# Four-block transformer kernel on eight cores: the last normalisation split around GpSimd's power, the output stored by token tile

## The chip, the cores and the metric

One Trainium2 chip, all 8 of its NeuronCores. Each core runs the same program on its own share of the input. The metric is the device time of the slowest core in microseconds (us), from launch to end. The profile below is of one execution, on the core that took longest in it.

## The reference

The input x has 16 sequences of 256 tokens with 128 features. Four blocks follow, each with a normalisation ahead of it and another behind it:

```python
x = x + layernorm(attention(layernorm(x)))           # 16 heads
x = x + layernorm(moe_0(layernorm(x)))               # 8 experts, top 2, and a shared one
x = x + layernorm(linear_attention(layernorm(x)))
x = x + layernorm(moe_1(layernorm(x)))               # 16 experts, top 2 in groups, and a shared one
```

with layernorm(v) = (v - mean) / sqrt(var + 1e-5) over the 128 features of a token. The change lies in the last line: the outer layernorm of the last block, its addition to x, and the storing of the result.

## The kernel before, in words

Each core has two sequences, called streams (n = 0, 1). The 256 tokens of a stream are two token tiles (t = 0, 1) of 128 tokens, one token per partition. x, the residual, lies in SBUF as [128 partitions, stream, token tile, 128 features] in fp32. The program is written by engine: TensorE, VectorE (`dve`), ScalarE, GpSimd (`pool`) and SyncE (`sp`) each have a list of calls in an order that is written out by hand, and the engines wait for each other through semaphores. There is no planner. `own` is a counter of VectorE's own finished steps: `own.done(ins, name...)` counts an instruction, `own.after(name...)` waits for the last one counted under that name. The waits are in order: an instruction behind a wait on the same engine waits too.

The blocks are numbered as stages 1 to 4. At the end of stage 4 each stream goes through the same steps:

- ScalarE copies the sum of the experts to SBUF (`make_outT`, line 995), and TensorE turns it back to tokens on partitions, two transposes into one PSUM bank (`transpose_back`, line 523). The bank is called "back"; `branch_of(4, n, t)` is its half for a token tile.
- VectorE takes statistics of each token tile (`stat_rows`, line 1490), mean and variance (`stat_means`, line 1495), and adds epsilon (`stat_vars`, line 1499, which sets `var_ready`).
- GpSimd raises the variance of both tiles to the power -0.5, one instruction of 128x2 (`inverse_stds`, line 1306, which sets `rstd_ready`). It is called the power below.
- VectorE waits for it and writes (branch - mean) * rstd to y, one instruction for each tile (`last_norm`, line 1557), and then adds y to x, one instruction for the stream (`last_add`, line 1567), which counts `x_final`. Its three waits are for the first tile of the norm, for the residual's own shift (`shifted`, done long before) and for the second tile of the norm (line 1566). `branch_taken`, counted by the last reader of the bank, is what frees the bank.
- SyncE waits for `x_final` and stores the stream (line 409), 128 KB in one transfer; at the end it waits for all stores.

On VectorE the two streams are interleaved by hand, as the end of its list shows:

```python
stat_vars(4, 0, "branch")
last_norm(0)
stat_rows(4, 1, "branch")
stat_means(4, 1, "branch")
stat_vars(4, 1, "branch")
last_add(0)
last_norm(1)
last_add(1)
```

GpSimd's last calls are the two powers, in the order of the streams. SyncE's queue before the stores holds the loads of the inputs and weights: x (line 381), the weights of the attention (from line 383, the fifth and sixth load on line 387), and nine chunks of the experts' weights of 576 KB each (line 406), each with waits ahead of it. Elsewhere in the kernel `add_branch` (line 1530) adds a scaled branch to x with one instruction for each tile, `make_y` (line 1510) normalises x with two scalars per token, and `take_shift` (line 1552) takes one scalar per token from x.

Of the kernel before, what the change touches and what calls it, by code (L numbers as in the profile page):

```python
# [23 lines left out]
ALU = mybir.AluOpType  # L24
# [4 lines left out]
P = 128  # L29
STREAMS = 2  # L30
N = 256
TT = N // P
# [47 lines left out]
STAT_NO, Y_NO, BACK_NO, TAKE_NO = {}, {}, {}, {}  # L80
# [89 lines left out]
def build(nc, a, out):  # L170
    with ExitStack() as ctx:  # L171
        def sb(name, shape, dt=F32):
            return ctx.enter_context(nc.sbuf_tensor(name, shape, dt))

        def sem(name):
            return ctx.enter_context(nc.semaphore(name))

        def hi_lo(make, name, shape):
# [3 lines left out]
        x = sb("x", [P, STREAMS, TT, P])  # L182
        y = sb("y", [P, STREAMS, TT, P])
# [4 lines left out]
        mean_var, rstd = ({k: sb(f"{v}_{k}", [P, STREAMS, TT] + w) for k in ("branch", "y")}  # L188
                          for v, w in (("mean_var", [2]), ("rstd", [])))
# [74 lines left out]
        out_stored, x_final = sem("out_stored"), sem("x_final")  # L264
        var_ready, rstd_ready, y_ready = sem("var_ready"), sem("rstd_ready"), sem("y_ready")
# [13 lines left out]
        outT_done, back_done, branch_taken = sem("outT_done"), sem("back_done"), sem("branch_taken")  # L279
# [29 lines left out]
        def chunk_raw(j):  # L309
            return raw[:, j % SLOTS * CHUNK:(j % SLOTS + 1) * CHUNK]  # L310
# [24 lines left out]
        def tile(v, t):  # L335
            return v[:, t * P:(t + 1) * P]
# [7 lines left out]
        def branch_at(stage, n):  # L344
            return at("out", n) if stage == 3 else at("back", stage, n)
# [33 lines left out]
        @block.sync  # L379
        def _(sp):  # L380
            sp.dma_start(x[:, 0, :, :], a["x"][0].rearrange("(t p) d -> p t d", p=P)).then_inc(x_loaded[0], 16)

            sp.dma_start(raw[:, 0:INNER // 2], a["w_qkv"][:, 0:INNER // 2]).then_inc(attn_w_loaded[0], 16)
            sp.dma_start(raw[:, 2 * INNER:3 * INNER], a["w_qkv"][:, 2 * INNER:]).then_inc(attn_w_loaded[1], 16)
            sp.dma_start(x[:, 1, :, :], a["x"][1].rearrange("(t p) d -> p t d", p=P)).then_inc(x_loaded[1], 16)
            for c0 in (INNER // 2, 3 * INNER // 2):
                sp.dma_start(raw[:, c0:c0 + INNER // 2], a["w_qkv"][:, c0:c0 + INNER // 2]).then_inc(attn_w_loaded[2], 16)
            sp.dma_start(raw[:, 3 * INNER:], a["w_out"]).then_inc(attn_w_loaded[3], 16)
            sp.dma_start(small[:, :], a["small"]).then_inc(small_loaded, 16)
            sp.dma_start(const[:, CONST_FIRST:], a["const"][:, CONST_FIRST:]).then_inc(const_rest_loaded, 16)  # L390

            for j in range(CHUNKS0 + CHUNKS1):
                if j < SLOTS:
                    sp.wait_ge(attn_hi_done, (4, 4, 5)[j])
                    sp.wait_ge(qkw_lo_done, 4)
                    if j:
                        sp.wait_ge(vow_lo_done, j)
                else:
                    sp.wait_ge(chunk_hi_done, j - SLOTS + 1)
                    if j - SLOTS < CHUNKS0:  # L400
                        sp.wait_ge(chunk0_lo_done, 3 * (j - SLOTS + 1))
                    else:
                        sp.wait_ge(chunk1_lo_done, 3 * (j - SLOTS - CHUNKS0 + 1))
                src = a["w0"][:, j * CHUNK:(j + 1) * CHUNK] if j < CHUNKS0 else \
                    a["w1"][:, (j - CHUNKS0) * CHUNK:(j - CHUNKS0 + 1) * CHUNK]
                sp.dma_start(chunk_raw(j), src).then_inc(chunk_loaded[j % SLOTS], 16)
            for n in range(STREAMS):
                sp.wait_ge(x_final, n + 1)
                sp.dma_start(out[n].rearrange("(t p) d -> p t d", p=P), x[:, n, :, :]).then_inc(out_stored, 16)
            sp.wait_ge(out_stored, 16 * STREAMS)  # L410

        @block.tensor
        def _(pe):
# [1059 lines left out]
        def _(dve):  # L1473
            own = Steps(dve, dve_step)

            def stat_rows(stage, n, kind):
                if kind == "branch":
                    if stage == 1:
                        dve.wait_ge(branch_taken, TAKE_NO[stage, n] + 1)
                    elif stage == 3:  # L1480
                        dve.wait_ge(lin_out_done, n + 1)
                    else:
                        dve.wait_ge(back_done, BACK_NO[stage, n] + 1)
                elif stage == 0:
                    dve.wait_ge(x_loaded[n], 16)
                else:
                    x_ready(stage, n)
                for t in range(TT):
                    src = x[:, n, t, :] if kind == "y" else branch_of(stage, n, t)
                    own.done(dve.bn_stats(stats[:, n, t, :], src), "rows", stage, n, kind)  # L1490
# [6 lines left out]
            def stat_vars(stage, n, kind):  # L1497
                own.after("means", stage, n, kind)
                dve.tensor_scalar(var_eps[:, n, :], mean_var[kind][:, n, :, 1], EPS, None, ALU.add).then_inc(var_ready, 1)  # L1499
# [19 lines left out]
            def branch_of(stage, n, t):  # L1519
                return y[:, n, t, :] if stage == 1 else tile(branch_at(stage, n), t)  # L1520
# [30 lines left out]
                for t in range(TT):  # L1551
                    own.done(dve.tensor_scalar(x[:, n, t, :], x[:, n, t, :], shift[:, n, t:t + 1], None, ALU.subtract), "shifted", n)

            def last_norm(n):
                dve.wait_ge(rstd_ready, STAT_NO[4, n, "branch"] + 1)
                for t in range(TT):
                    ins = dve.tensor_scalar(y[:, n, t, :], branch_of(4, n, t), mean_var["branch"][:, n, t, 0:1],  # L1557
                                            rstd["branch"][:, n, t:t + 1], ALU.subtract, ALU.mult)
                    if t < TT - 1:
                        own.done(ins, "last", n)  # L1560
                ins.then_inc(branch_taken, 1)

            def last_add(n):
                own.after("last", n)
                own.after("shifted", n)
                dve.wait_ge(branch_taken, TAKE_NO[4, n] + 1)
                dve.tensor_tensor(x[:, n, :, :], x[:, n, :, :], y[:, n, :, :], ALU.add).then_inc(x_final, 1)  # L1567

            def split_qk(half, k):
                c0 = k * INNER + half * INNER // 2  # L1570
# [667 lines left out]
            h_lo_half(27)  # L2238
            stat_means(4, 0, "branch")
            stat_vars(4, 0, "branch")  # L2240
            last_norm(0)
            stat_rows(4, 1, "branch")
            stat_means(4, 1, "branch")
            stat_vars(4, 1, "branch")
            last_add(0)
            last_norm(1)
            last_add(1)


def constants():  # L2250
# [71 lines left out]
```

## Time and profile before

| | |
|---|---|
| time, median of 3 runs | 198.59 us (198.13 to 198.6) |
| time of the profiled execution | 198.95 us |
| its span on the slowest core, core 7 | 197.2 us |
| spans of the 8 cores | 193.7 to 197.2 us |
| busy share of the span: TensorE matmul, VectorE, ScalarE, GpSimd | 86%, 75%, 67%, 57% |
| wait of VectorE for the power in `last_norm` (line 1557) | 1.4 us, 2 times |
| VectorE, `last_norm`, one instruction | 408 ns, 4 in all |
| VectorE, `last_add`, one instruction | 426 ns, 2 in all |
| stores | 2 of 128 KB, 1.9 us from issue to landing |

A span reaches from the first to the last instruction of a core; the time of the execution has some 1.75 us more. The busy shares are means over the whole span, and the parts of the program differ much from each other: near the end TensorE has run out of work. Line numbers are those of the kernel before. In rows from the timeline the first number is the start in us from the span's beginning, the second the time from the start of the first to the end of the last instruction merged in the row (x2 means two), and brackets tell how long the engine was idle just before and who ended that. SPq is SyncE's queue: a row there is the time that the issue of a transfer takes, not the transfer. Rows of traffic by stretch give the stretch, its length, the busy time of PE, PEld, DVE, ACT and POOL (with their instructions), the granted TensorE clock, the mean busy share of the 16 DMA engines, and GB/s.

### The profile page before, as it was taken

Reading aid. Unit: us, or ns where it says so; the run is one execution under the profiler, and the core shown is the slowest. Engines: PE = TensorE matmul, PEld = TensorE weight load, DVE = VectorE, ACT = ScalarE, POOL = GpSimd, SP = SyncE. Lnnn points to the kernel's source line nnn. Section 1 sums busy time; section 2 is a strip of 40 time slices with the busy share of each in tenths; the row PEclk is TensorE's granted clock in tenths of the full one; section 3 lists DMA queues with packets and bytes.
Section 4 is the critical chain, followed back from the end, with each engine's and each line's share of the span. In section 5 each row is a group of like instructions: output and inputs, shape, how many; then the busy total and the mean of one; then the engine's idle time right before and its main releaser. Section 6 shows DMA issues by size and latency. Waiting matters only on the chain. (4 is left out here: it accounts for less than half of the span.)

```text
span 197.2 us, 4115 instructions; the slowest of 8 cores (193.7 to 197.2 us)
## 1 busy us (share of the span) xinstructions
PE 169.4 (86%) x1318; PEld 143.8 (73%) x1318; DVE 148.1 (75%) x444; ACT 132.4 (67%) x339; POOL 111.9 (57%) x148
## 2 busy tenths in 40 slices
PE   0179999999999998999999999997799998775970
PEld 0079877887786885897989999993594987674850
DVE  1278656568556967769998969988778688998973
ACT  2246899999999999999735674750130169984720
POOL 1043464749979996770437698767115145458641
PEclk9999999999999999999999999999999999999996
DMA  5882500300331230312000000000000000000001
GB/s 88 219 313 55 202 7 0 120 3 2 120 125 29 94 120 0 123 38 83 5 0 0 3 0 0 3 0 2 3 0 0 0 3 0 3 0 0 3 2 53
DMA packets 3701, 8.98 MB, mean 46 GB/s; under 512 B 352, under 2 KB 1504, under 8 KB 3680
## 3 DMA queue, kind: packets, MB, share of 16 engines
q1 hardware_dynamic: 3392, 8.39, 14.0%
q10 hardware_dynamic: 288, 0.33, 0.8%
q8 instruction: 11, 0.18, 0.4%
q14 instruction: 10, 0.08, 0.2%
HBM read 8.45 MB, written 0.26 MB: 44 GB/s over the span
## 5 line engine op out<-in xcount | busy, mean ns | idle before, releaser
L1345 POOL TENSOR_TENSOR hw_lo<-h,hw_hi 128x512 fp32r<-128x512 f32 (+1 forms) x28 | 31.4, 1140 | 17.9 <-ACT hw_hi L1022 17.2
L1312 POOL TENSOR_SCALAR probs<-probs,inv_sum 128x256 f32<-128x256 f32 x64 | 29.6, 476 | 12.0 <-DVE inv_sum L1625 11.9
L150 PE MATMUL bank<-yT_hi,up_hi 128*128 128x256 f32 x108 | 31.6, 293 | 0.8 <-DVE x L1530 0.4
L961 ACT ACTIVATE probs<-bank,neg_max 128x256 f32<-128x256 f32 x64 | 31.1, 536 | 1.7 <-DVE neg_max L1620 1.7
L152 PE MATMUL bank<-yT_hi,up_lo 128*128 128x256 f32 x108 | 30.2, 279 | 0.0
L151 PE MATMUL bank<-yT_lo,up_hi 128*128 128x256 f32 x108 | 30.2, 279 | 0.0
L1620 DVE TENSOR_REDUCE neg_max<-bank 128x2 f32<-128x512 f32 x32 | 21.3, 681 | 4.9 <-PE bank L473 4.9
L1022 ACT ACTIVATE hw_hi<-h 128x512 fp32r<-128x512 f32 (+1 forms) x28 | 17.0, 615 | 8.0 <-DVE h L1825 3.3
L150 PEld LDWEIGHTS bank<-yT_hi,up_hi 128*128 128x128 f32 x108 | 20.5, 189 | 1.5 <-DVE x L1530 0.6
L975 ACT ACTIVATE pT<-bank 128x512 f32<-128x512 f32 x32 | 20.2, 662 | 0.4 <-PE bank L492 0.4
L151 PEld LDWEIGHTS bank<-yT_lo,up_hi 128*128 128x128 f32 x108 | 20.4, 189 | 0.0
L152 PEld LDWEIGHTS bank<-yT_hi,up_lo 128*128 128x128 f32 x108 | 20.3, 188 | 0.0
L492 PE MATMUL bank<-const,probs 128*128 128x128 f32 x128 | 19.5, 278 | 0.0
L1825 DVE TENSOR_TENSOR h<-bank,h 128x512 f32<-128x512 f32 x24 | 16.2, 686 | 3.2 <-PE bank L576 2.5
L961 ACT ACTIVATION_READ_ACCUMULATOR probs<-bank,neg_max 128x1 f32 x64 | 17.2, 270 | 0.0
L504 PE MATMUL bank<-pT,values 128*64 128x256 f32 x128 | 16.9, 390 | 0.2 <-issue 0.2
L492 PEld LDWEIGHTS bank<-const,probs 128*128 128x128 f32 x128 | 14.3, 141 | 3.5 <-issue 1.9
L150 PE MATMUL bank<-hw_hi,down_hi 128*128 128x256 f32 x54 | 15.8, 292 | 0.7 <-DVE h L1805 0.3
L1008 ACT ACTIVATE silu<-bank 128x512 f32<-128x512 f32 x18 | 10.7, 594 | 6.8 <-DVE h L1801 5.2
L152 PE MATMUL bank<-hw_hi,down_lo 128*128 128x256 f32 x54 | 15.2, 282 | 0.0
L151 PE MATMUL bank<-hw_lo,down_hi 128*128 128x256 f32 x54 | 15.2, 281 | 0.0
L918 ACT ACTIVATE yT_hi<-bank 128x256 fp32r<-128x256 f32 x8 | 3.1, 390 | 17.0 <-PE bank L448 17.0
(207 smaller groups left out, 505.8 us busy)
## 6 DMA issues: line engine op xcount, KB each, us to landing
raw<-in_w SPq DMA_DIRECT2D x9, 576.0 KB, 3.8
raw<-in_w_qkv SPq DMA_DIRECT2D x3, 256.0 KB, 8.4
raw<-in_w_qkv SPq DMA_DIRECT2D x1, 512.0 KB, 8.5
raw<-in_w_out SPq DMA_DIRECT2D x1, 512.0 KB, 9.3
small<-in_small SPq DMA_DIRECT2D x1, 431.0 KB, 9.7
const<-in_const SPq DMA_DIRECT2D x1, 269.0 KB, 9.4
x<-in_x SPq DMA_DIRECT2D x2, 128.0 KB, 6.5
raw<-in_w_qkv ACTq DMA_DIRECT2D x1, 256.0 KB, 6.0
```

The costliest lines, as they stand in the source:

```text
L150: pe.matmul(out, wh, xh, start=start, stop=False)
L151: pe.matmul(out, wh, xl, start=False, stop=False)
L152: return pe.matmul(out, wl, xh, start=False, stop=stop)
L492: ins = pe.transpose(b[:, j * N + q * P:j * N + (q + 1) * P], probs[:, u % 4, q * N + j * P:q * N + (j + 1) * P], ident)
L504: ins = pe.matmul(b[DH * head:DH * head + DH, 0:N], v, pT[:, (2 * g + head) % 4, j * N:(j + 1) * N], start=(j == 0), stop=(j == 1))
L961: ins = act.activation(probs[:, u % 4, q * N:(q + 1) * N], at("score", u)[:, q * N:(q + 1) * N], ACT.Exp, bias=neg_max[:, u % 4, q:q + 1], ...
L975: act.activation(pT[:, u % 4, :], at("t", u)[:, :], ACT.Copy).then_inc(t_read, 1)
L1022: act.activation(h_w[m % W_RING][0][:, 0:w], h[m % H_RING][:, 0:w], ACT.Copy).then_inc(h_hi_done, 1)
L1312: ins = pool.tensor_scalar(v, v, inv_sum[:, u % 4, q:q + 1], 1.0, ALU.mult, ALU.mult)
L1345: pool.tensor_tensor(h_w[m % W_RING][1][:, cols], h[m % H_RING][:, cols], as32(h_w[m % W_RING][0][:, cols]), ALU.subtract)\
L1620: dve.tensor_reduce(neg_max[:, u % 4, :], at("score", u)[:, :].rearrange("p (q k) -> p q k", q=2), AX, ALU.max, negate=True).then_inc(max_ ...
L1825: dve.tensor_tensor(v, g, v, ALU.mult).then_inc(h_done, 1)
```

## The change

The outer layernorm of the last block is taken apart. `last_centre` writes branch - mean to y and no longer waits for the power; it waits for the means instead, and it frees the bank. `last_add` now runs for each token tile: it waits for the power, then computes x = y * rstd + x in one instruction. `x_final` counts token tiles in place of streams, and SyncE stores each token tile by itself, 64 KB. In VectorE's list the centring stands where the norm stood in each stream; the two additions of stream 0 stand where its one addition stood, and GpSimd's list is the same.

```diff
--- before.py
+++ after.py
@@ -405,9 +405,10 @@
                     a["w1"][:, (j - CHUNKS0) * CHUNK:(j - CHUNKS0 + 1) * CHUNK]
                 sp.dma_start(chunk_raw(j), src).then_inc(chunk_loaded[j % SLOTS], 16)
             for n in range(STREAMS):
-                sp.wait_ge(x_final, n + 1)
-                sp.dma_start(out[n].rearrange("(t p) d -> p t d", p=P), x[:, n, :, :]).then_inc(out_stored, 16)
-            sp.wait_ge(out_stored, 16 * STREAMS)
+                for t in range(TT):
+                    sp.wait_ge(x_final, n * TT + t + 1)
+                    sp.dma_start(out[n, t * P:(t + 1) * P], x[:, n, t, :]).then_inc(out_stored, 16)
+            sp.wait_ge(out_stored, 16 * STREAMS * TT)
 
         @block.tensor
         def _(pe):
@@ -1551,20 +1552,22 @@
                 for t in range(TT):
                     own.done(dve.tensor_scalar(x[:, n, t, :], x[:, n, t, :], shift[:, n, t:t + 1], None, ALU.subtract), "shifted", n)
 
-            def last_norm(n):
+            def last_centre(n):
+                own.after("means", 4, n, "branch")
+                for t in range(TT):
+                    ins = dve.tensor_scalar(y[:, n, t, :], branch_of(4, n, t), mean_var["branch"][:, n, t, 0:1], None, ALU.subtract)
+                    if t < TT - 1:
+                        own.done(ins, "centred", n)
+                ins.then_inc(branch_taken, 1)
+
+            def last_add(n, t):
                 dve.wait_ge(rstd_ready, STAT_NO[4, n, "branch"] + 1)
-                for t in range(TT):
-                    ins = dve.tensor_scalar(y[:, n, t, :], branch_of(4, n, t), mean_var["branch"][:, n, t, 0:1],
-                                            rstd["branch"][:, n, t:t + 1], ALU.subtract, ALU.mult)
-                    if t < TT - 1:
-                        own.done(ins, "last", n)
-                ins.then_inc(branch_taken, 1)
-
-            def last_add(n):
-                own.after("last", n)
                 own.after("shifted", n)
-                dve.wait_ge(branch_taken, TAKE_NO[4, n] + 1)
-                dve.tensor_tensor(x[:, n, :, :], x[:, n, :, :], y[:, n, :, :], ALU.add).then_inc(x_final, 1)
+                own.after("centred", n)
+                if t == TT - 1:
+                    dve.wait_ge(branch_taken, TAKE_NO[4, n] + 1)
+                dve.scalar_tensor_tensor(out=x[:, n, t, :], in0=y[:, n, t, :], scalar=rstd["branch"][:, n, t:t + 1],
+                                         in1=x[:, n, t, :], op0=ALU.mult, op1=ALU.add).then_inc(x_final, 1)
 
             def split_qk(half, k):
                 c0 = k * INNER + half * INNER // 2
@@ -2238,13 +2241,15 @@
             h_lo_half(27)
             stat_means(4, 0, "branch")
             stat_vars(4, 0, "branch")
-            last_norm(0)
+            last_centre(0)
             stat_rows(4, 1, "branch")
             stat_means(4, 1, "branch")
             stat_vars(4, 1, "branch")
-            last_add(0)
-            last_norm(1)
-            last_add(1)
+            last_add(0, 0)
+            last_add(0, 1)
+            last_centre(1)
+            last_add(1, 0)
+            last_add(1, 1)
 
 
 def constants():
```

## Rows read from the trace of the kernel before

**Rows 1.** The page's first line: span, instructions and spread of the cores.

```profile
span 197.2 us, 4115 instructions; the slowest of 8 cores (193.7 to 197.2 us)
```

**Rows 2.** The timeline of core 7 from 191.1 us: start us, us, engine, line, operation.

```profile
191.20 0.44 PE L523 MATMUL bank<-const,outT 128*128 128x128 f32 x2 [0.57 <-ACT outT L995]
...
192.48 0.17 DVE L1499 TENSOR_SCALAR var_eps<-mean_var_branch 128x2 f32<-128x2 f32 x1
192.59 0.43 DVE L1567 TENSOR_TENSOR x<-x,y 128x256 f32<-128x256 f32 x1
192.73 0.83 POOL L1306 TENSOR_TENSOR rstd_branch<-var_eps,const 128x2 f32<-128x2 f32 x1 [2.42 <-DVE var_eps L1499]
193.05 2.27 SPq L409 DMA_DIRECT2D out<-x  x2
```

**Rows 3.** The chain of waits, its last steps: start us, us, what.

```profile
193.60 0.74 DVE y L1557 x2
...
194.37 0.05 DVEq L1566
...
194.46 0.42 DVE x L1567
```

**Rows 4.** SyncE: sizes and landing, issues (ns; timeline), second chunk's landing, traffic by stretch.

```profile
raw<-in_w SPq DMA_DIRECT2D x9, 576.0 KB, 3.8
out<-x SPq DMA_DIRECT2D x2, 128.0 KB, 1.9
...
L409 SPq DMA_DIRECT2D out<-x x2: 395/397/399, 193.0 to 194.9; - x2
...
2.67 3.00 SPq L387 DMA_DIRECT2D raw<-in_w_qkv  x2
17.59 0.33 SPq L406 DMA_DIRECT2D raw<-in_w  x1
18.03 0.36 SPq L406 DMA_DIRECT2D raw<-in_w  x1
...
DMA to landing us min/median/max: 4.9/4.9/4.9
...
195.50:196.00 0.50, 0.00 (x0) 0.00 (x0) 0.00 (x0) 0.00 (x0) 0.00 (x0) 0.50 0.30 90
196.00:196.20 0.20, 0.00 (x0) 0.00 (x0) 0.00 (x0) 0.00 (x0) 0.00 (x0) 0.50 1.06 305
196.20:196.40 0.20, 0.00 (x0) 0.00 (x0) 0.00 (x0) 0.00 (x0) 0.00 (x0) 0.50 0.44 126
```

**Rows 5.** The timeline of GpSimd, the power of stream 0 in stage 4.

```profile
189.62 0.70 POOL L1306 TENSOR_TENSOR rstd_branch<-var_eps,const 128x2 f32<-128x2 f32 x1 [0.72 <-DVE var_eps L1499]
```

**Rows 6.** VectorE: a group by shape (busy us, mean ns), then pairs on the timeline.

```profile
L1530 DVE SCALAR_TENSOR_TENSOR x<-y,rstd_branch,x 128x128 f32<-128x128 f32 x4 | 1.2, 348 | 0.2 <-POOL rstd_branch L1306 0.2
...
64.17 0.61 DVE L1530 SCALAR_TENSOR_TENSOR x<-y,rstd_branch,x 128x128 f32<-128x128 f32 x2 [0.23 <-POOL rstd_branch L1306]
...
162.93 0.59 DVE L1510 TENSOR_SCALAR y<-x,mean_var_y,rstd_y 128x128 f32<-128x128 f32 x2
...
164.14 0.48 DVE L1552 TENSOR_SCALAR x<-x,shift 128x128 f32<-128x128 f32 x2
```

**Rows 7.** The timeline of VectorE and GpSimd around three other powers.

```profile
149.23 0.69 DVE L1877 TENSOR_TENSOR kv<-kw,qkvr 128x512 f32<-128x512 f32 x1
149.40 1.06 POOL L1306 TENSOR_TENSOR rstd_branch<-var_eps,const 128x2 f32<-128x2 f32 x1 [0.86 <-DVE var_eps L1499]
...
152.49 1.29 DVE L1887 TENSOR_TENSOR qs<-bank,qg 128x512 f32<-128x512 f32 x2
152.66 0.69 POOL L1306 TENSOR_TENSOR rstd_y<-var_eps,const 128x2 f32<-128x2 f32 x1 [1.17 <-DVE var_eps L1499]
...
162.05 0.18 DVE L1759 TENSOR_TENSOR quad<-four 128x32 f32<-128x32 f32 x1
162.07 0.72 POOL L1306 TENSOR_TENSOR rstd_y<-var_eps,const 128x2 f32<-128x2 f32 x1 [0.95 <-DVE var_eps L1499]
```

## The prediction

> **What bounds the kernel now.** I began with the spans of the cores: the slowest, core 7, has 197.2 us [rows 1] and the execution took 198.95 us, so 1.75 us lie around the span. The change touches nothing ahead of the last branch, so of the other 190 us I needed only the point at which they hand over: the two transposes of stream 1 start at 191.20 and end at 191.64 [rows 2], and from there on TensorE and ScalarE have no work. Next I read the chain of waits from its end [rows 3] beside the timeline of the same microseconds [rows 2]. The reader is to see one strict sequence on stream 1. Its var_eps starts at 192.48 and takes 0.17 (to 192.65); GpSimd's power starts at 192.73 and takes 0.83 (to 193.56); VectorE's pair of `last_norm` starts at 193.60 (0.74, to 194.34); the wait of line 1566 and the addition follow, 194.46 to 194.88. Beside the power VectorE does only the addition of stream 0, 192.59 to 193.02, and then stands still for 0.58 us.
>
> Behind it the stores remain. SyncE's two issues reach from 193.05 over 2.27 us [rows 2], each takes 0.397 us [rows 4], so the second starts at 193.05 + 2.27 - 0.40 = 194.92, 0.04 after the addition. A store of 128 KB lands 1.9 us after its issue [rows 4], here at 196.82; the remaining 0.4 us to 197.2 are the end of the program. The end is thus set by power, then norm, then addition, then store.
>
> **Part 1: the order on VectorE at the end.** Removed for each stream: a norm pair that waited for the power, and one 128x256 addition. Added: a centring pair (bank minus mean) that doesn't wait, and a pair of scale-and-add.
>
> For stream 0 the centring moves ahead of the end of power 0, which takes 0.70 us from 189.62 [rows 5]; all of it is over before stream 1's transposes arrive at 191.64, so it is costed at nothing. That cover is 1.3 us deep (191.64 - 189.62 - 0.70). If it were gone, the pair's 0.6 us would count.
>
> For stream 1 the new sequence on VectorE is worked out from 192.59, where the old addition of stream 0 started.
> - The scale-and-add pair of stream 0: the same form (y, scalar, x, all 128x128 in SBUF) took 0.61 as a pair and 348 ns each [rows 6]. So 192.59 to 193.20, 0.18 longer than the 0.43 it replaces.
> - Independent instructions overlap by 0.06 (var_eps ends at 192.65, the next starts at 192.59) [rows 2], so the centring pair starts at 193.14. Bounds: 0.48, a pair with one scalar from SBUF [rows 6], and 0.74, the old pair with two scalars from PSUM [rows 3]. A pair with two scalars from SBUF took 0.59 [rows 6]; the second scalar is thus worth 0.11, and I take 0.74 - 0.11 = 0.63: to 193.77.
> - The power of stream 1 now runs beside two-input work of VectorE for longer. In the trace a power takes 0.69 or 0.70 alone [rows 5] or beside an operation that reads one input from PSUM (152.49 and 152.66), but 1.06 beside a 128x512 product with both inputs in SBUF (149.23 to 149.92): it ends at 150.46, 0.54 after that product [rows 7]. Power 1 of this kernel ends 193.56, also 0.54 after the old addition's end at 193.02 [rows 2]. So the new pair should push it to 193.20 + 0.54 = 193.74. Lower bound 193.43 (0.70, undisturbed): beside 128x32 operations with both inputs in SBUF, 0.18 each, a power took 0.72, so it can slip in between short ones [rows 7]. Upper bound: the centring blocks it too, to 193.88 (with 0.74), and it ends at 194.42. I take 193.74, the row that fits twice.
> - The Trainium skill, "SBUF — State Buffer", section "Who interferes with whom", says that a VectorE instruction with two SBUF inputs contends with a GpSimd instruction that reads SBUF, and that one with at most one SBUF input outside the two-port modes doesn't. The rows above agree on both halves; by this rule the pair of scale-and-adds holds the power back and the centring from PSUM doesn't.
> - VectorE saw the old power 0.04 after its end (193.56 to 193.60), here 193.78; a separate wait costs 0.05 [rows 3], and `last_add` has three or four. The centring allows a start from 193.71. I take 193.80 for the first scale-and-add of stream 1, so it ends at 194.15, the second at 194.41. The waits of the second lie beside the first; the centring of its tile is long done. The last arithmetic ends 0.47 earlier than 194.88.
>
> VectorE instructions queued behind the new waits: only these adds, and nobody but SyncE waits for them. PSUM bank 3 or 7 comes free earlier, and nothing takes it again.
>
> **Part 2: four stores in place of two.** SyncE saw the old addition after 0.03 to 0.04 (193.02 to 193.05). The stores of stream 0 can issue at about 192.98 and 193.4 and are off the queue by 193.9, while the first of stream 1 comes due at 194.15 + 0.03 = 194.18. Its issue takes 0.40, to 194.58, though the last tile is ready at 194.41: the queue now is late next. Between two neighbouring loads, with waits in between, SyncE needed 18.03 - 17.59 - 0.33 = 0.11 [rows 4], so the last issue starts at 194.69, 0.23 before the old 194.92. So 0.24 of the 0.47 gained on VectorE is given back to the queue.
>
> The last store carries 64 KB in place of 128. In the old one the packets kept the 16 DMA engines busy for 0.5 x 0.30 + 0.2 x 1.06 + 0.2 x 0.44 = 0.45 us [rows 4]; half is 0.22. From the nearest other row: 576 KB land in 3.8 us, so (3.8 - 1.9) / 448 x 64 = 0.27 less; the other end is nothing, if the fixed part is all that counts. I take 0.22, since it is the same kind of packet.
>
> **Sum.** 0.23 + 0.22 = 0.45 us earlier: span 196.75, and 198.95 - 0.45 = 198.50 for the profiled execution, which lies 0.36 above the median 198.59 of the runs; from the median, 198.14. Best bounds together: power 193.48 (0.54 behind the first add alone), centring 0.48 (start 193.56, 0.24 earlier), no gap on the queue (0.11), landing 0.27 (0.05 more): a gain of 0.85, 197.7. Worst bounds: power at 194.42, start 0.13 later at 194.55 (0.75 later than taken) and no gain in landing (0.22): a loss of 0.52, 199.1. A run of this kernel can tell some 0.3%, 0.6 us, from no change; my gain of 0.45 lies under it.
>
> **Rivals.**
> - *The power slips in and the store shrinks in full.* For it: power 0.72 beside short operations [rows 7]. Against: 0.54 behind the whole operation, twice. 0.7 to 0.85 us, 197.8.
> - *The cover fails.* Either the power is blocked by the centring as well (start 0.75 later: 198.14 + 0.75 = 198.9), or a 64 KB store lands as late as one of 128 KB and the queue eats the remainder (198.4 to 198.6). The change then does what it says and nothing is seen of it. Against the first: the operation that read PSUM didn't disturb a power [rows 7]; for the second: 1.9 us is mostly not transfer.
> - *The store queue stalls, slower.* Two loads issued from 2.67 took 3.00 us together [rows 4], 1.5 us of issue each in place of 0.4. If the last store met that, it would cost 1.10: 198.14 + 1.10 = 199.2. It decides from an issue of 0.40 + 0.45 + 0.60 = 1.45 us. Against it: at 2.67 four loads of 1 MB in all lay ahead; here it is 192 KB, and the two loads of 576 KB from 17.59 issued in 0.33 and 0.36 [rows 4].
> - *The stores follow one another whole, slower.* Four times 1.68 (1.9 - 0.22) from 192.98 end at 199.7, 2.9 after 196.82: 201.5. Against it: the load issued at 18.03 landed 4.9 later, at 22.93, 1.54 after the one of 17.59 (21.39), though one alone takes 3.8 [rows 4]. The Trainium skill, "SBUF — State Buffer", section "The DMA setup-cost knee (why "@ 1 MiB" ≠ asymptote)", speaks against this change: each transfer pays about 2 us that don't shrink with its bytes, so the largest single transfer is the best. By that the four stores would pay it four times; the pair of loads shows that neighbours share it.
>
> **How the numbers follow.** Forecast, a gain of 0.2 to 0.7 around 198.1 (197.9 to 198.4): 0.55, of which 0.10 lies beyond 0.6 us. The larger gain: 0.15. The failing cover, within 0.6 us of before: 0.20. The two slower rivals: 0.08 and 0.02. So faster by over 0.3%: 0.25; within: 0.65; slower: 0.10. The range takes in the larger gain and the failing cover, and leaves out the slower rivals: 197.6 to 198.9, where the runs of before already spread from 198.13 to 198.6.
>
> **What would show each step.** In the new timeline: scale-and-adds of stream 0 as a pair of about 0.6 from just behind var_eps; the centring of stream 1 right behind them, 0.5 to 0.75, with no idle time of VectorE before it; the power of stream 1 0.9 to 1.05 long and ending about 0.54 after the pair; the last scale-and-add 0.45 to 0.5 earlier against stream 1's transposes; the last store's issue directly behind the one before it, and its landing 1.6 to 1.7 after issue. Wrong would be: idle time of VectorE before the last pair with GpSimd as its releaser (power blocked longer), issues of SyncE over 0.4 us, or a landing of 1.9 or more.

## The result, and the profile after

The changed kernel takes 197.77 us in the median of 8 runs (197.32 to 198.01), the kernel before 198.61 in 8 runs beside it (198.13 to 199.2). The ratio is 0.9949, with a 95% interval of 0.9933 to 0.9965: 0.84 us between the medians, 0.7 to 1.3 by the interval. So it is faster by more than 0.3%, where the prediction's likeliest case was a gain of 0.45 us, under that mark. The measured time lies in the stated range. Two later executions, of 213.3 and 215.98 us, met a slower state, with a granted clock of 0.83 to 0.84 on two cores, and are left out of every figure here.

Two profiles of this kernel can't be compared by their spans: the cores of one run alone lie between 192.8 and 195.8 us, by what happens in the first 190 us, which the change doesn't touch. The tail can be compared, from the start of stream 1's last two transposes to the end of the span. Here and below it is taken from the trace without rounding, as the views print spans to 0.1 us alone. On the eight cores it is 5.94 to 5.97 us before and 5.20 to 5.23 after; the means are 5.96 and 5.22, a gain of 0.74. That lies within the interval of the ratio, so nothing besides the tail is needed to explain the result.

The page's first line of the changed kernel, against [rows 1]:

```profile
span 195.8 us, 4123 instructions; the slowest of 8 cores (192.8 to 195.8 us)
```

Its timeline on the slowest core, core 5 (start us, us, engine, line, operation), against [rows 2]; the last two rows are from two stretches of SyncE's timeline, the first with the first issue of stream 1, the second with both:

```profile
188.84 0.60 DVE L1558 TENSOR_SCALAR y<-bank,mean_var_branch 128x128 f32<-128x128 f32 x2
189.01 0.70 POOL L1307 TENSOR_TENSOR rstd_branch<-var_eps,const 128x2 f32<-128x2 f32 x1 [0.72 <-DVE var_eps L1500]
...
190.58 0.44 PE L524 MATMUL bank<-const,outT 128*128 128x128 f32 x2 [0.56 <-ACT outT L996]
191.05 0.50 DVE L1491 BATCH_NORM_STATS2 stats<-bank 128x6 f32<-128x128 f32 x2 [1.61 <-PE bank L524]
191.58 0.25 DVE L1496 BATCH_NORM_AGGREGATE mean_var_branch<-stats 128x2 f32<-128x6 f32 x2
191.86 0.17 DVE L1500 TENSOR_SCALAR var_eps<-mean_var_branch 128x2 f32<-128x2 f32 x1
191.97 0.62 DVE L1569 SCALAR_TENSOR_TENSOR x<-y,rstd_branch,x 128x128 f32<-128x128 f32 x2
192.11 0.76 POOL L1307 TENSOR_TENSOR rstd_branch<-var_eps,const 128x2 f32<-128x2 f32 x1 [2.41 <-DVE var_eps L1500]
192.50 0.60 DVE L1558 TENSOR_SCALAR y<-bank,mean_var_branch 128x128 f32<-128x128 f32 x2
193.02 0.61 DVE L1569 SCALAR_TENSOR_TENSOR x<-y,rstd_branch,x 128x128 f32<-128x128 f32 x2
...
193.40 0.33 SPq L410 DMA_DIRECT2D out<-x  x1
193.40 0.80 SPq L410 DMA_DIRECT2D out<-x  x2
```

The reader sees three pairs of VectorE without a gap from 191.97 to 193.63: scale-and-add of stream 0, centring of stream 1, scale-and-add of stream 1. No bracket stands behind them, so none waited. The power ends at 192.11 + 0.76 = 192.87, before the last pair starts. The last addition ends 3.05 behind the transposes (193.63 - 190.58), where it was 3.69 before. SyncE's last two issues start at 193.40 and end at 194.20. The transfers by line (KB each, us from issue to landing), against [rows 4]:

```profile
out<-x SPq DMA_DIRECT2D x4, 64.0 KB, 1.6
```

The view of the store's line (ns of one issue, least, median, most; first and last start):

```profile
L410 SPq DMA_DIRECT2D out<-x x4: 333/385/428, 192.4 to 193.8; - x4
```

The chain of waits, its last steps, against [rows 3]:

```profile
192.24 0.35 DVE x L1569
192.59 0.35 DVE y L1558 x2
192.94 0.08 issue
193.02 0.02 DVEq L167
193.04 0.15 DVE x L1569
```

GpSimd has left the chain; in its place stands VectorE's own work. The last issue is the longest of the four, 0.43, so it starts at 193.77 (194.20 - 0.43), 3.19 behind the transposes (before: 194.92 - 191.20 = 3.72). Its store lands 1.64 later, where the last store of before took 1.86, both without rounding.

### The profile page after: what moved, and what is told of

It is laid out like the page before. It is cut to its first block and busy times, and to the rows that moved or that the text cites. A ratio compares the mean times of both kernels' runs of the same rounds, so it can differ in the third digit from the quotient of the medians.

```text
span 195.8 us, 4123 instructions; the slowest of 8 cores (192.8 to 195.8 us)
## 1 busy us (share of the span) xinstructions
PE 168.6 (86%) x1318; PEld 143.2 (73%) x1318; DVE 147.9 (76%) x446; ACT 131.8 (67%) x339; POOL 111.9 (57%) x148
## 5 line engine op out<-in xcount | busy, mean ns | idle before, releaser
L962 ACT ACTIVATE probs<-bank,neg_max 128x256 f32<-128x256 f32 x64 | 32.2, 580 | 0.9 <-DVE neg_max L1623 0.9
L976 ACT ACTIVATE pT<-bank 128x512 f32<-128x512 f32 x32 | 21.1, 699 | 0.4 <-PE bank L493 0.4
L962 ACT ACTIVATION_READ_ACCUMULATOR probs<-bank,neg_max 128x1 f32 x64 | 19.9, 314 | 0.0
```

Source lines behind the costliest of these rows:

```text
L962: ins = act.activation(probs[:, u % 4, q * N:(q + 1) * N], at("score", u)[:, q * N:(q + 1) * N], ACT.Exp, bias=neg_max[:, u % 4, q:q + 1], ...
L976: act.activation(pT[:, u % 4, :], at("t", u)[:, :], ACT.Copy).then_inc(t_read, 1)
```

## The experiments

Each kernel is described by the same measures in us: the tail on its eight cores, and as means over them the end of the last addition and the start of the last store's issue, both counted from the transposes, and the length of stream 1's power.

| kernel | tail, 8 cores | last addition | last issue starts | power | ratio to before, 95% |
|---|---|---|---|---|---|
| before | 5.94 to 5.97 | 3.69 | 3.72 | 0.83 | |
| changed | 5.20 to 5.23 | 3.05 | 3.19 | 0.76 | 0.9949, 0.9933 to 0.9965 |
| changed, again | 5.20 to 5.27 | 3.05 | 3.19 | 0.76 | 0.9940, 0.9916 to 0.9964 |
| part 1 alone | 5.31 to 5.33 | 3.05 | 3.08 | 0.76 | 0.9978, 0.9958 to 0.9998 |
| part 2 alone | 5.61 to 5.70 | 3.39 | 3.59 | 0.69 | 0.9980, 0.9961 to 0.9999 |
| early adds | 5.02 to 5.20 | 2.87 | 3.02 | 0.69 | 0.9936, 0.9913 to 0.9960 |
| early adds, two queues | 4.86 to 4.89 | 2.87 | 2.91 | 0.69 | 0.9945, 0.9922 to 0.9968 |
| one long add | 5.52 to 5.59 | 3.19 | 3.51 | 0.69 | one run |
| one long add, waits early | 5.32 to 5.35 | 3.14 | 3.31 | 0.86 | one run |
| centring first | 5.60 to 5.63 | 3.01 | 3.59 | 0.69 | one run |

The tails of a kernel's eight cores agree within 0.09 us, early adds excepted, which is finer than the ratios, whose intervals are some 0.6 to 1 us wide. So the parts are told apart by the tails.

**The changed kernel again.** The same kernel.

> The changed kernel once more, as the measure for the other three on the same chip. Tail, from the start of stream 1's last transposes to the end of the span: 5.2 us, as in its first profile (195.8 - 190.58), where the kernel before had 6.0 (197.2 - 191.20). If the 0.84 us between the medians came from the tail alone, the ratio to the kernel before is about 0.996.

Tail 5.20 to 5.27, ratio 0.994. The first profile stands for the kernel.

**Part 1 alone.** The changed kernel with whole stores:

```diff
-                for t in range(TT):
-                    sp.wait_ge(x_final, n * TT + t + 1)
-                    sp.dma_start(out[n, t * P:(t + 1) * P], x[:, n, t, :]).then_inc(out_stored, 16)
-            sp.wait_ge(out_stored, 16 * STREAMS * TT)
+                sp.wait_ge(x_final, (n + 1) * TT)
+                sp.dma_start(out[n].rearrange("(t p) d -> p t d", p=P), x[:, n, :, :]).then_inc(out_stored, 16)
+            sp.wait_ge(out_stored, 16 * STREAMS)
```

> Part 1 alone: centring and scale-and-add as in the changed kernel, but each stream stored whole, 128 KB. Theory A (the power slips in between the two scale-and-adds of stream 0, VectorE ends 0.63 earlier, the store still lands 1.9 after issue): tail 6.0 - 0.63 = 5.35, ratio to before near 0.997. Theory B (the prediction's sum: VectorE 0.47 earlier): 5.5. Theory C (most of the gain lies in the smaller stores): tail 5.7 or more, ratio 0.9985 or more.

The mean tail is 5.32: 0.64 of the 0.74 us come from part 1 alone, as theory A has it, and not the 0.47 of the prediction's sum. VectorE's timeline on its slowest core:

```profile
192.18 0.61 DVE L1568 SCALAR_TENSOR_TENSOR x<-y,rstd_branch,x 128x128 f32<-128x128 f32 x2
192.71 0.60 DVE L1557 TENSOR_SCALAR y<-bank,mean_var_branch 128x128 f32<-128x128 f32 x2
193.23 0.60 DVE L1568 SCALAR_TENSOR_TENSOR x<-y,rstd_branch,x 128x128 f32<-128x128 f32 x2
```

The view of its store's line:

```profile
L409 SPq DMA_DIRECT2D out<-x x2: 394/396/398, 192.8 to 193.9; - x2
...
DMA to landing us min/median/max: 1.8/1.8/1.8
```

The order on VectorE is the changed kernel's, and the one store of stream 1 issues right behind the addition but lands later.

**Part 2 alone.** The kernel before with this, and with the changed kernel's stores:

```diff
-                dve.wait_ge(branch_taken, TAKE_NO[4, n] + 1)
-                dve.tensor_tensor(x[:, n, :, :], x[:, n, :, :], y[:, n, :, :], ALU.add).then_inc(x_final, 1)
+                for t in range(TT):
+                    if t == TT - 1:
+                        dve.wait_ge(branch_taken, TAKE_NO[4, n] + 1)
+                    dve.tensor_tensor(x[:, n, t, :], x[:, n, t, :], y[:, n, t, :], ALU.add).then_inc(x_final, 1)
```

> Part 2 alone: norm as before, the addition cut into one instruction for each tile, each tile stored by itself. Theory A: the second issue of stream 1 comes some 0.15 later than the one issue of before, since SyncE needs 0.40 for the first, and the 64 KB land 0.3 sooner: tail 5.8 to 5.9, ratio 0.999 (same). Theory C: tail 5.5, ratio 0.9975. The prediction's rival of a stalling queue: issues over 0.4 us, tail above 6.0.

The mean tail is 5.64, a gain of 0.32, between the figures of A and C. The timeline of its slowest core:

```profile
192.33 0.50 DVE L1570 TENSOR_TENSOR x<-x,y 128x128 f32<-128x128 f32 x2
192.50 0.69 POOL L1307 TENSOR_TENSOR rstd_branch<-var_eps,const 128x2 f32<-128x2 f32 x1 [2.40 <-DVE var_eps L1500]
...
193.22 0.73 DVE L1558 TENSOR_SCALAR y<-bank,mean_var_branch,rstd_branch 128x128 f32<-128x128 f32 x2 [0.39 <-POOL rstd_branch L1307]
193.87 0.48 DVE L1570 TENSOR_TENSOR x<-x,y 128x128 f32<-128x128 f32 x2
```

Cutting the addition moved VectorE's end 0.30 earlier (3.69 to 3.39). The power is 0.69 long in place of 0.83, since stream 0's addition now comes in two short pieces (0.14). The first tile's addition doesn't wait for the second tile's norm: it starts 0.08 before that pair ends, where it started 0.13 after (0.21). The pair of additions is 0.48 long in place of 0.43 (0.05 lost). Of these 0.30 the queue takes back 0.17, as the last issue stands behind the one before it and starts at 3.59 in place of 3.72; the other 0.19 of the tail's gain are the earlier landing of the smaller store. No issue was longer than 0.44, so the queue didn't stall. Neither of the first theories came out. A took 0.3 for the landing and had not counted what cutting the addition does on VectorE; C gave the gain to the smaller stores, which by themselves come to almost nothing here (0.19 less 0.17).

**Early adds.** Stream 0's scale-and-adds in VectorE's idle time:

```diff
             last_centre(0)
+            last_add(0, 0)
+            last_add(0, 1)
             stat_rows(4, 1, "branch")
             stat_means(4, 1, "branch")
             stat_vars(4, 1, "branch")
-            last_add(0, 0)
-            last_add(0, 1)
             last_centre(1)
```

> The changed kernel with the two scale-and-adds of stream 0 moved ahead of stream 1's statistics, into VectorE's idle time. Nothing with two SBUF inputs then runs beside the power of stream 1. Theory A (such an operation is what held it): the power takes 0.70 in place of 0.76, VectorE idles until its end, and the last pair starts 0.15 to 0.17 earlier: tail 5.05, ratio some 0.001 under that of the changed kernel. Rival (the power's length doesn't depend on VectorE): power 0.76, tail 5.1. Rival (the centring is what holds it): the power is longer than 0.76 and ends 0.54 after the centring, tail 5.5.

The timeline of its slowest core:

```profile
192.62 0.17 DVE L1500 TENSOR_SCALAR var_eps<-mean_var_branch 128x2 f32<-128x2 f32 x1
192.70 0.60 DVE L1558 TENSOR_SCALAR y<-bank,mean_var_branch 128x128 f32<-128x128 f32 x2
192.87 0.69 POOL L1307 TENSOR_TENSOR rstd_branch<-var_eps,const 128x2 f32<-128x2 f32 x1 [2.41 <-DVE var_eps L1500]
193.60 0.61 DVE L1569 SCALAR_TENSOR_TENSOR x<-y,rstd_branch,x 128x128 f32<-128x128 f32 x2 [0.29 <-POOL rstd_branch L1307]
```

With only the centring beside it the power takes 0.69, and VectorE waits for it again (0.29). The last addition comes 0.18 earlier (3.05 to 2.87), the mean tail is 5.07. That the centring holds the power is refuted.

**Early adds, two queues.** Besides, the last store goes out through ScalarE:

```diff
                 for t in range(TT):
+                    if n * TT + t == STREAMS * TT - 1:
+                        continue
                     sp.wait_ge(x_final, n * TT + t + 1)
...
             make_outT(4, 1)
+            act.wait_ge(x_final, STREAMS * TT)
+            act.dma_start(out[STREAMS - 1, N - P:N], x[:, STREAMS - 1, TT - 1, :]).then_inc(out_stored, 16)
```

> As the kernel with early adds, and the last store is issued by ScalarE, which has no work left, in place of SyncE behind the store before it. Theory A (SyncE's issue of 0.35 to 0.40 is what holds the last store): it issues 0.03 to 0.05 after the last addition, at 2.92 behind the transposes in place of 3.05; tail 5.09 - 0.13 = 4.95, ratio 0.993. Rival (stores from two queues share the DMA engines and land later, or ScalarE's issue is slower): tail 5.1.

The timeline of its slowest core:

```profile
193.37 0.61 DVE L1573 SCALAR_TENSOR_TENSOR x<-y,rstd_branch,x 128x128 f32<-128x128 f32 x2 [0.30 <-POOL rstd_branch L1311]
...
194.02 0.35 ACTq L1296 DMA_DIRECT2D out<-x  x1
```

Its transfers by line (KB each, us to landing):

```profile
out<-x SPq DMA_DIRECT2D x3, 64.0 KB, 1.6
out<-x ACTq DMA_DIRECT2D x1, 64.0 KB, 1.6
```

The addition ends at 193.98 and ScalarE issues at 194.02. Both queues land after 1.6. The mean tail is 4.88, 0.20 less than with early adds alone. The issue came 0.11 earlier (3.02 to 2.91), and from there the store landed after 1.58 in place of 1.67, in the mean of the eight cores. The trace shows two parts of these 0.09: ScalarE's issue takes 0.35 where SyncE's last one takes 0.43, and on two cores of early adds the last store landed after 1.76 and 1.79 where the other six have 1.62 to 1.65. Why those two were late is not shown.

**One long add.** Stream 0's two scale-and-adds as one of 128x256, with a fourth wait in front of it:

```diff
+                if n == 0 and t == 0:
+                    return
                 if t == TT - 1:
                     dve.wait_ge(branch_taken, TAKE_NO[4, n] + 1)
+                if n == 0:
+                    dve.scalar_tensor_tensor(out=x[:, n, :, :], in0=y[:, n, :, :], scalar=rstd["branch"][:, n, t:t + 1],
+                                             in1=x[:, n, :, :], op0=ALU.mult, op1=ALU.add).then_inc(x_final, TT)
+                    return
```

> The changed kernel with the two scale-and-adds of stream 0 made one instruction of 128x256, which leaves out the first tile's own deviation (both tiles are scaled by the second's). Theory A (a power waits for the one operation with two SBUF inputs that runs as it asks for its inputs, and ends 0.54 to 0.55 after it): the operation takes 0.43, the power 0.83 in place of 0.76, as in the kernel before; VectorE then waits for it, last addition at 2.36 + 0.04 + 0.61 = 3.0 behind the transposes. Rival (a scale-and-add holds GpSimd less than a plain addition of two tensors): power 0.76 or less, last addition at 2.87. The prediction's rule (held by the whole of stream 0's work): power 0.83 too, but it said 1.0 for the pair, where 0.76 was seen.

No theory's last addition came (3.19), and the run doesn't tell them apart: the power takes 0.69, but the addition starts only after the power's start. The chain of waits shows why:

```profile
191.67 0.04 DVE var_eps L1500
191.70 0.05 issue
191.75 0.05 DVEq L167
191.80 0.05 issue
191.85 0.05 DVEq L167
191.90 0.05 issue
191.94 0.05 DVEq L1570
191.99 0.04 issue
192.04 0.48 DVE x L1572
```

Four waits ahead of an instruction leave three separate steps in VectorE's queue, 0.05 each with 0.05 between them, though all four conditions were met long before. The addition started 0.37 behind var_eps, and GpSimd's power (191.91) was under way first. The tail is long because both tiles of stream 0 reach the store queue at once. To tell the theories apart, the addition has to start before the power.

**One long add, waits early.** As above, with those four waits ahead of stream 1's statistics:

```diff
             last_centre(0)
+            last_waits(0)
             stat_rows(4, 1, "branch")
```

> As the kernel with one long scale-and-add of 128x256 for stream 0 (both tiles scaled by the second's deviation, so the first tile's own is left out), with the four waits of that instruction, all long met, moved ahead of stream 1's statistics. In the run before, three separate waits of 0.05 us each with 0.05 between them put it 0.37 behind the start of var_eps, and the power was under way first. Without them it should start 0.08 to 0.11 behind, and end about 0.53 behind, when the power (start at 0.24) is 0.29 old. Theory A (a power waits for the one operation with two SBUF inputs that runs as it asks, and ends 0.54 behind it): power 0.81 to 0.85. Rival (a scale-and-add does not hold GpSimd, and the 0.76 of the changed kernel has another cause): 0.70 to 0.76. Had the power been held by all of stream 0's work in the changed kernel, as the prediction had it, it would have been 1.0 there.

The timeline of its slowest core:

```profile
192.28 0.17 DVE L1500 TENSOR_SCALAR var_eps<-mean_var_branch 128x2 f32<-128x2 f32 x1
192.35 0.48 DVE L1579 SCALAR_TENSOR_TENSOR x<-y,rstd_branch,x 128x256 f32<-128x256 f32 x1
192.52 0.86 POOL L1307 TENSOR_TENSOR rstd_branch<-var_eps,const 128x2 f32<-128x2 f32 x1 [2.69 <-DVE var_eps L1500]
```

Now the addition starts 0.07 behind var_eps and ends at 192.83, and the power ends at 193.38, 0.55 later. A scale-and-add that runs as the power starts does hold GpSimd; theory A stands, with one limit. One long add and part 2 alone show that what starts after the power doesn't hold it: there an instruction with two SBUF inputs started 0.12 and 0.04 after the power, and the power took 0.69.

**Centring first.** Stream 1's centring ahead of stream 0's scale-and-adds:

```diff
+            last_centre(1)
             last_add(0, 0)
             last_add(0, 1)
-            last_centre(1)
```

> The changed kernel with stream 1's centring ahead of stream 0's scale-and-adds. The work on VectorE is the same. Theory A on the power: beside the centring, which reads one input and that from PSUM, it takes 0.69 to 0.70. Rival (the centring holds it): 0.9 or more. Theory A on the queue: stream 0's stores become due 0.5 later, so all four issues follow one another, and the last starts at about 2.25 + 3 x 0.46 = 3.6 behind the transposes in place of 3.22, though the last addition ends at 3.05 as before: tail 5.55 to 5.6. Rival (a ready queue issues as the tiles come): tail 5.2.

The timeline of its slowest core:

```profile
192.48 0.60 DVE L1558 TENSOR_SCALAR y<-bank,mean_var_branch 128x128 f32<-128x128 f32 x2
192.65 0.69 POOL L1307 TENSOR_TENSOR rstd_branch<-var_eps,const 128x2 f32<-128x2 f32 x1 [2.40 <-DVE var_eps L1500]
193.00 1.13 DVE L1569 SCALAR_TENSOR_TENSOR x<-y,rstd_branch,x 128x128 f32<-128x128 f32 x4
193.37 1.77 SPq L410 DMA_DIRECT2D out<-x  x4
```

The power is 0.69 beside the centring, and VectorE ends at 3.01, even 0.04 earlier than in the changed kernel. Yet the tail is 5.61: the four issues stand in one row, 1.77 us together, and the last starts 3.59 behind the transposes. The order on VectorE matters less for its own end than for when the first tiles reach the store queue.

**Both once more, on one chip.** The changed kernel and the one with two queues.

> The changed kernel again, beside the version with early adds and two queues on one chip. Ratio to before 0.9945 to 0.996.

> Early adds and two queues again. Its tail behind the last transposes was 4.8 to 4.9 us in place of 5.2. If that is all that differs, its median lies 0.3 to 0.35 us under that of the changed kernel and its ratio 0.0017 lower; if the slowest core's time is set by more than its own tail (the spread of the cores ahead of it), less than 0.15 us is seen.

The changed kernel has 197.78 us and 0.9954 (0.9940 to 0.9969), the version with two queues 197.60 and 0.9929 (0.9911 to 0.9947). The tails are 5.20 to 5.27 and 4.86 to 4.93. Over all runs of both, the means are 197.72 (20 runs) and 197.55 (17): 0.17 apart with a standard error of 0.11. The version's tail is shorter on every core, by 0.34 in the mean, but that its time beats the changed kernel's isn't settled.

## Why the prediction missed

The order of events was as predicted: the centring hides the power, VectorE has no idle time before the last pair, the queue of the stores is late next, and the smaller store lands sooner. One step failed, how long the power is held, and one term of the sum was mis-sized by more than that step cost, the distance between the last two issues. Against the transposes the prediction's sum was an issue of the first store of stream 1 at 2.98 (194.18 - 191.20), 0.51 to the next, and a landing 0.22 sooner. Measured: 2.82, 0.38, and 0.22. That is 0.16 + 0.13 = 0.29 us more, and 0.45 + 0.29 = 0.74, the mean gain of the tail.

- *The power beside two-input work* ("I take 193.74, the row that fits twice"). This step failed. Both rows [rows 2, 7] had one long instruction beside the power; I read them as if two short ones in a row were one of their joint length. In the changed kernel the first scale-and-add ends at 191.97 + 0.35 = 192.32, and the power at 192.87, 0.55 behind it and not behind the pair (192.59). A power takes 0.69 or 0.70 with nothing in the way; in four cases it ends 0.54 to 0.55 behind the one instruction with two SBUF inputs that is running as it starts: 0.76 long here, 0.83 before, 0.86 in the long add with early waits, 1.06 in [rows 7]. The second short instruction, which starts 0.13 after the power, doesn't hold it again; why it doesn't is not shown. The third power of [rows 7], which the prediction took for one that slips in between short operations, fits as well: it ends at 162.79, 0.56 behind the product that ran as it started (162.23), though another with two SBUF inputs began meanwhile:

```profile
162.27 0.19 DVE L1763 TENSOR_TENSOR quad<-quad,const 128x32 f32<-128x32 f32 x1
```

So the rows of before already spoke for the single instruction. The Trainium skill, "SBUF — State Buffer", section "SBUF: two separate sides", gives the shared pair to whichever of the two instructions starts first, "for the whole instruction"; the traces agree for the power that waits, and the unit is the single instruction. The rival in which the power slips in had this right, with a chance of 0.15. Its time of 197.8 is close to the measured one partly by luck: its other half, a store that shrinks by more than the 0.22 taken, did not come, and the closer issues below made up for it.

- *So the start of the last pair* was not at 193.80 but right behind the centring, 0.15 earlier; the waits of `last_add` cost nothing there, as VectorE was still at the centring when it came to them. Of the 0.15 the power's step carries 0.09, as the centring "allows a start from 193.71" by the prediction's own account; the rest is the centring pair, which took 0.60 (taken: 0.63, bounds 0.48 and 0.74), and the overlap of neighbouring instructions. VectorE ended 0.64 earlier, not 0.47.
- *The store queue* (issue 0.40 and a gap of 0.11, from two loads). This term was off the most, by 0.13: the first of the two issues took 0.33 and the gap was 0.04. That the last tile waits for the queue was right: it is ready at 193.63 and issues at 193.77, where 0.03 is the usual lag, so 0.11 are the queue's.
- *Landing.* This term was right: 1.86 before and 1.64 after on the two profiled cores, 0.22 less, as half of the traffic had it (0.22); the slope of [rows 4] gave 0.27. In part 1 alone the 128 KB take 1.84.
- *The slower rivals.* No issue exceeded 0.44 in any of these kernels, far from the 1.45 at which the stall would decide; issues over 0.4, which the prediction named as a sign of being wrong, came by 0.03 in the changed kernel without a stall. Its 1.5 us of issue for each of the two early loads was a mean: without rounding and merging they took 2.15 and 0.80. The stores overlap: SyncE's last two issues are 0.38 apart, and the tail ends 5.22 behind the transposes, not 2.9 us later than before. The Trainium skill, "SBUF — State Buffer", section "The DMA setup-cost knee (why "@ 1 MiB" ≠ asymptote)", has about 2 us in each transfer that don't scale with its bytes. The trace agrees that most of a store's time doesn't (1.64 for 64 KB, 1.86 for 128 KB); but neighbours spend it side by side, and only the last store's counts for the end.
- *The parts.* Part 1 alone gains 0.64, part 2 alone 0.32, both 0.74. They don't add up, as part 2 shortens stretches that part 1 takes away otherwise (the delay of the power, the gap ahead of the addition). On top of part 1, smaller stores are worth 0.10 (5.32 to 5.22): the last issue comes 0.12 later, and from there to the end it takes 0.22 less.
- *The chances.* The forecast of 0.45 lay under the mark of 0.6 us, with 0.25 for more. With the power's step right the sum would have been 0.45 + 0.09 = 0.54, still under the mark; with the distance of the issues right as well, 0.67, above it.

Left open: why a second instruction that follows at once doesn't hold the power again, and whether the time of the version with two queues is really lower.

## What to carry to other kernels

Where an engine is held by another's instruction, as GpSimd was here, count from the end of the one instruction that is running as the held one starts, not from the end of the sequence: cutting a long instruction in two can free the other engine though it makes the first one's work longer, as part 2 alone did (power 0.83 to 0.69, additions 0.43 to 0.50). At the end of a kernel take apart what needs the late value from what doesn't, and then follow the result into the store queue, which sees tiles in the order in which they are finished. A gain at the end is read best against the last event that the change doesn't touch, since whole spans scatter by more than such a gain.

## What was not expected of the hardware

A wait that is long met isn't free where VectorE has little else to do meanwhile: in one long add each separate step took 0.05 us, with 0.05 more to the next, and three of them put the addition 0.37 behind var_eps in place of the 0.07 without them. Ahead of the last pair of the changed kernel such steps stand too, but the centring still ran, and no gap is seen. A power on GpSimd that is held by VectorE doesn't hold VectorE in turn for long: the scale-and-add pair beside it took 0.62, alone 0.61.
